# The last product of the softmax division, moved from VectorE to GpSimd

## The chip, the cores and the metric

The kernel runs on one core of a Trainium2 chip. The metric is the device time of one execution in microseconds, the median of several runs. The engines are named as in the profile: PE is TensorE, DVE VectorE, ACT ScalarE, POOL GpSimd, SP the engine that issues most transfers.

## The reference

Eight sequences of 64 image and 128 text tokens, 192 wide, pass through a patch embedding and two blocks, all in float32. What matters here, cut:

```python
h = concat([tok(x), txt])
# block "attn": windowed causal softmax attention and linear attention side by side, then an MLP
attn = softmax(where(mask, -10000, q k^T * scale));  ao = (attn @ v) @ attn_proj_w + attn_proj_b
num = q2 . cumsum(k2 v2);  den = q2 . cumsum(k2) + 1e-4;  so = ln((num / den) @ ssm_out_w + ssm_out_b)
x2 = x + (ao + so) @ out_w + out_b;  x2 + gelu(ln(x2) @ mlp_w1 + mlp_b1) @ mlp_w2 + mlp_b2
# block "ffn": causal softmax attention, then 8 experts, the 2 best of each token
x = x + softmax(q k^T / 4) @ v @ proj_w + proj_b
x = x + moe(ln(x))
```

Each of the three attentions has 12 heads of 16 and ends in a division: the product of weights and values over the sum of the weights.

## The kernel before

**Streams and turns.** The eight sequences are four pairs. Two streams, x and y, take one pair each, in two turns, u = 0 and u = 1. A stream has its own buffers (suffix `_x` or `_y`) and half of PSUM. One turn is a list of steps, phase "a" (embedding, softmax attention with window, linear attention, MLP) and phase "f" (ffn block up to the router's logits). After both turns come routing, the experts and the sum of their rows.

**What sets the order.** The string WOVEN says, letter by letter, whose step comes next. `all_turns(eng, parts)` walks it once for each engine and issues that engine's part of each step, so every engine's queue has the same order of steps, and each engine works through its own queue strictly in turn. Between the engines stand semaphore waits: `need(eng, name, i, k)`.

**A softmax layer**, for three groups g of four heads: S (scores on PE, their maximum on DVE), R (the maxima are turned on PE, and `with_max` on DVE, line 1054, adds them to q), then ST and V for each g. ST: turned scores on PE, exponential on ACT (line 898). V: values on PE, copy from PSUM to `OT[:, g, :]` on ACT (line 844), then `divided` on DVE: transpose of OT into `rec` (line 1066), reciprocal of the sums (line 1069), transpose back (line 1071), product OT x rec in place (line 1074). Buffer `rec` is one for each stream, so `divided` waits at its start until the product of the group before is done (semaphore `OT`). After the third group PE multiplies OT with the projection: `a_proj` in the attn block, `f_proj` in the ffn block, each waiting for all three products.

**The linear attention** uses the same `divided` for its groups (step sV), but its product is already on POOL (line 1402). Its first step, sqkv, has on DVE L1084 (input in PSUM), L1087 (`e_ssm` and `r_ssm`, both in SBUF) and a shuffle (L1091).

**POOL's queue** holds, besides that product: the reciprocal roots of the norms (`rstd`, line 1350), two sums in the step lnm, scatters of token rows in the second turn (`early_rows`: for the stream y one at each of S, ST, sST and sV), and `f_ln2`. That part is issued as one block at step ln2 of the ffn block: the root (L1348, L1350), the sum `hx_all` (L1371), a wait for DVE's three `xhat` (line 1024, step ln2x), and the copy of xhat to `xh_all` (L1374).

**Order around the ends of the ffn layers** in WOVEN. First turn: x V2, y V0, y ST1, x fproj, x ln2, y V1, y ST2, x ln2x, x x2T, x logit, y V2, x h0, x ln0 (next turn), y fproj. Second turn: x V2, y V1, y ST2, x fproj, x ln2, y V2, x ln2x, y fproj, y ln2, x x2T.

Of the kernel before, what the change touches and what calls it, by code (L numbers as in the profile page):

```python
# [22 lines left out]
ALU = mybir.AluOpType  # L23
# [65 lines left out]
def build(nc, d, out):  # L89
    ctx = ExitStack()  # L90
    with ctx:
# [6 lines left out]
        SEM, PER = {}, {}  # L98
# [6 lines left out]
        def need(eng, name, i, k=None):  # L105

            eng.wait_ge(SEM[name], i * PER[name] + (PER[name] if k is None else k))
# [64 lines left out]
        LAYERS = ("attn", "ssm", "ffn")  # L172
# [31 lines left out]
                sem(f"{n}_ln_{s}", per)  # L204
            return c

        ON_POOL = ("ssm",)

        def norms(c):

# [20 lines left out]
        def nth(uses, which, u):  # L231
            return len(uses) * u + uses.index(which)
# [105 lines left out]
        def first_to(c, step):  # L338

            k = turn_steps.index(step)  # L340
            place = [[i for i, w in enumerate(WOVEN) if w == n][k] for n in "xy"]
            return place[c.index] == min(place)

        def all_turns(eng, parts):

            at = {w: iter([(u, *step) for u in range(TURNS) for step in turn_steps]) for w in "xy"}
            for w in WOVEN:
                u, ph, name, g = next(at[w])
                if (ph, name) in parts:
                    parts[ph, name](phases[w + ph], u, g)  # L350
# [641 lines left out]
        def _(dve):  # L992
# [57 lines left out]
            def with_max(c, u, _):  # L1050

                need(dve, f"{c.n}_R_ps", use(c, u))
                for g in range(GROUPS):
                    dve.scalar_tensor_tensor(out=c.qT[:, g, :], in0=c.qT[:, g, :], scalar=q_rows[:, 0:1],
                                             in1=c.ps[:, 3, 0:COLS], op0=ALU.mult, op1=ALU.add)\
                       .then_inc(SEM[f"{c.n}_qmax"], 1)

            def divided(c, layer, u, g):

                n = c.n  # L1060
                i = nth(LAYERS, layer, u)
                need(dve, f"{n}_O", i, g + 1)
                if g or i:
                    need(dve, f"{n}_OT", i, g)
                o = c.OT[:, g, :]
                dve.transpose(c.rec[:], o).then_inc(SEM[f"{n}_div"], 1)  # L1066
                need(dve, f"{n}_div", i, 3 * g + 1)
                total = c.rec[:].rearrange("p (n e) -> p n e", e=32)[:, :, HD]
                dve.reciprocal(c.rr[:], total).then_inc(SEM[f"{n}_div"], 1)
                need(dve, f"{n}_div", i, 3 * g + 2)  # L1070
                dve.transpose(c.rec[:], c.rr[:].unsqueeze(2).to_broadcast([P, GH * TILES, 32])).then_inc(SEM[f"{n}_div"], 1)  # L1071
                need(dve, f"{n}_div", i, 3 * g + 3)
                if layer not in ON_POOL:
                    dve.tensor_tensor(o, o, c.rec[:], ALU.mult).then_inc(SEM[f"{n}_OT"], 1)

            def V(c, u, g):
                divided(c, c.w, u, g)
# [26 lines left out]
            def a_sV(c, u, g):  # L1104
                divided(c, "ssm", u, g)
# [190 lines left out]
            for p in range(PAIRS):  # L1296
                dve.wait_ge(gat[p], 16)
                for k, done_ in enumerate(("ymid", "yout")):
                    for t in range(TILES):
                        n = TILES * p + t  # L1300
# [9 lines left out]
        def _(pool):  # L1310
# [65 lines left out]
            def scatter(n, k, j):  # L1376

                p, t = n // TILES, n % TILES
                pool.indirect_dma_start(out=xb_dram, out_offset=bass.IndirectOffsetOnAxis(ap=R.sidx[:, p, t, k:k + 1], axis=0),  # L1379
                                        in_=xh_all[:, p, t, :], in_offset=None).then_inc(scat[j], 16)  # L1380

            def early_rows(k, start):

                def part(c, u, g):
                    if u == 1 and not first_to(c, ("f", "logit", 0)):
                        if k == 1 and start + g == 0:
                            for w in (X, Y):
                                need(pool, f"{w.n}_xh", 0)
                            pool.wait_ge(SEM["ids"], 1)
                            pool.wait_ge(SEM["slots"], 1)  # L1390
                        if k == 0 and start + g == 0:
                            pool.wait_ge(scat[0], 16 * AT_ONCE)
                            pool.wait_ge(SEM["ids"], 2)
                        scatter(start + g, k, 0)
                return part

            late_rows = early_rows(0, TILES)

            def a_sV(c, u, g):
                i = nth(LAYERS, "ssm", u)  # L1400
                need(pool, f"{c.n}_div", i, 3 * g + 3)
                pool.tensor_tensor(c.OT[:, g, :], c.OT[:, g, :], c.rec[:], ALU.mult).then_inc(SEM[f"{c.n}_OT"], 1)  # L1402
                late_rows(c, u, g)

            all_turns(pool, {
                ("a", "S"): early_rows(1, 0), ("a", "ST"): early_rows(1, TILES),
                ("a", "sST"): early_rows(0, 0), ("a", "sV"): a_sV,
                ("a", "ln0"): rstd("a0"), ("a", "so"): rstd("so"), ("a", "lnm"): a_lnm,
                ("f", "ln0"): rstd("f0"), ("f", "ln2"): f_ln2,
# [129 lines left out]
```

## Time and profile before

| | us |
|---|---|
| median of 3 runs | 674.32 (668.84 to 676.16) |
| profiled execution | 675.05 |
| its span | 673.3 |
| PE busy | 557.0 |
| DVE busy | 300.5 |
| ACT busy | 179.8 |
| POOL busy | 132.6 |

By stage: both turns take from 0 to about 484 us of the span, the routing until 514, the experts until 655, the last sum and the stores the rest. A softmax layer's steps lie from about 30 to 90, 170 to 235, 250 to 330 and 415 to 476 us. The granted TensorE clock is 0.879 of full speed on average; in this kernel it stands at one of two levels, 1.2 or 2.4 GHz (0.5 or 1.0).

Rows of the timeline give the start, the duration, the engine and line, and in brackets how long the engine had been idle and what released it. Several equal instructions in a row are one row (x3). PE is the matmuls, PEld the weight loads.

### The profile page before, as it was taken

Reading aid. Unit: us, or ns where it says so; the run is one execution under the profiler, and the core shown is the slowest. Engines: PE = TensorE matmul, PEld = TensorE weight load, DVE = VectorE, ACT = ScalarE, POOL = GpSimd, SP = SyncE. Lnnn points to the kernel's source line nnn. Section 1 sums busy time; section 2 is a strip of 40 time slices with the busy share of each in tenths; the row PEclk is TensorE's granted clock in tenths of the full one; section 3 lists DMA queues with packets and bytes.
Section 4 is the critical chain, followed back from the end, with each engine's and each line's share of the span. In section 5 each row is a group of like instructions: output and inputs, shape, how many; then the busy total and the mean of one; then the engine's idle time right before and its main releaser. Section 6 shows DMA issues by size and latency. Waiting matters only on the chain.

```text
span 673.3 us, 11596 instructions
## 1 busy us (share of the span) xinstructions
PE 557.0 (83%) x4952; PEld 367.5 (55%) x4952; DVE 300.5 (45%) x770; ACT 179.8 (27%) x283; POOL 132.6 (20%) x203
## 2 busy tenths in 40 slices
PE   6897988699997869989888799887603999999980
PEld 5554555566654656545456467544601666666650
DVE  1466576743666456465485453656330111111104
ACT  1423431123333213134220224233100322222220
POOL 5100011421100133100024231001251222222230
PEclk9799996799999669699677799999655999999995
DMA  8690000000000000000000002400012244444206
GB/s 234 165 341 3 2 1 2 1 0 1 1 2 2 13 12 19 19 2 1 2 7 25 7 0 54 100 3 1 1 47 68 72 121 112 120 118 119 80 23 216
DMA packets 39314, 35.66 MB, mean 53 GB/s; under 512 B 12790, under 2 KB 33501, under 8 KB 39263
## 3 DMA queue, kind: packets, MB, share of 16 engines
q1 hardware_dynamic: 36574, 29.59, 15.7%
q0 software_dynamic: 2688, 5.33, 2.6%
q8 instruction: 39, 0.64, 0.4%
q14 instruction: 13, 0.10, 0.0%
HBM read 23.08 MB, written 11.82 MB: 52 GB/s over the span
## 4 chain that ended last, share of the span: by engine, by line
PE 70%; DVE 16%; ACT 5%; DMA 3%; issue 3%; POOL 2%; DVEq 0%; POOLq 0%; SPq 0%; ACTq 0%
PE ps_y L499 36%; PE ps_x L499 31%; DVE negm_y L1046 2%; DVE negm_x L1046 2%; PE ps_x L516 1%; DVE xhat_x L1024 1%; DVE work_y L1100 1%; DVE g_work_x L1303 1%; DVE xhat_y L1024 1%; DMA xb_rows<-xh_all,r_sidx 1%; DVE work_x L1100 1%; PE ps_y L510 1%; POOL xb_rows L1379 1%; PE ps_x L510 1%; DVE st_y L1005 1%
## 5 line engine op out<-in xcount | busy, mean ns | idle before, releaser
L1286 DVE TENSOR_TENSOR work_y<-ps_y,b_pj 120x192 f32<-120x192 f32 x32 | 11.4, 358 | 125.0 <-PE ps_y L499 125.0
L499 PE MATMUL ps_y<-work_y 16*64 16x64 f32 (+5 forms) x960 | 38.8, 322 | 4.2 <-ACT OT_y L906 3.0
L499 PE MATMUL ps_x<-work_x 16*64 16x64 f32 (+5 forms) x960 | 38.8, 321 | 2.3 <-ACT OT_x L906 1.5
L975 ACT ACTIVATE work_x<-ps_x,b_fc 128x480 f32<-128x480 f32 x32 | 19.4, 658 | 75.6 <-PE ps_x L499 75.6
L499 PEld LDWEIGHTS ps_y<-work_y 16*64 16x64 f32 (+3 forms) x960 | 25.4, 164 | 22.0 <-issue 14.6
L499 PEld LDWEIGHTS ps_x<-work_x 16*64 16x64 f32 (+3 forms) x960 | 25.5, 164 | 19.5 <-issue 16.1
L1402 POOL TENSOR_TENSOR OT_x<-OT_x,rec_x 128x384 f32<-128x384 f32 x6 | 6.0, 995 | 151.2 <-DVE rec_x L1071 151.2
L1434 POOL DMA_INDIRECT home_rows<-work_y,home x32 | 32.0, 1001 | 8.5 <-issue 8.5
L499 PE MATMUL ps_y<-w_tok,work_x 128*120 128x192 f32 x192 | 32.0, 326 | 0.0
L499 PE MATMUL ps_y<-w_m,work_x 128*120 128x192 f32 x192 | 31.9, 326 | 0.0
L499 PEld LDWEIGHTS ps_y<-w_tok,work_x 128*120 128x120 f32 x192 | 31.0, 183 | 0.7 <-issue 0.7
L499 PEld LDWEIGHTS ps_y<-w_m,work_x 128*120 128x120 f32 x192 | 31.1, 183 | 0.0
L1379 POOL DMA_INDIRECT xb_rows<-xh_all,r_sidx x24 | 23.6, 985 | 32.2 <-DVE r_sidx L1206 19.1
L516 PE MATMUL ps_x<-identf,work_y 120*128 120x120 f32 x64 | 9.1, 290 | 24.6 <-DMA work_y<-xb_rows 24.6
L1432 POOL TENSOR_TENSOR pool_carrier<-eps 128x1 f32<-128x1 f32 x32 | 5.9, 186 | 101.0 <-DVE work_y L1286 100.3
L499 PE MATMUL ps_x<-g_work_y,w_fc 128*128 128x480 f32 (+1 forms) x64 | 24.2, 622 | 1.3 <-ACT g_work_y L933 1.3
L516 PEld LDWEIGHTS ps_x<-identf,work_y 120*128 120x128 f32 x64 | 7.2, 152 | 29.6 <-issue 29.6
L1348 POOL TENSOR_TENSOR ve_x<-mv_x,eps 128x3 f32<-128x3 f32 x10 | 1.9, 191 | 108.2 <-DVE mv_x L1009 108.2
L499 PE MATMUL ps_x<-g_work_y,w_m 128*128 128x480 f32 (+1 forms) x64 | 22.6, 597 | 0.0
L499 PE MATMUL ps_y<-work_y,V_y 64*32 64x192 f32 (+1 forms) x384 | 17.4, 376 | 5.2 <-DVE work_y L1100 3.5
L898 ACT ACTIVATE work_x<-ps_x 128x1792 f32<-128x1792 f32 x8 | 13.3, 1665 | 30.8 <-PE ps_x L499 30.8
L1066 DVE STREAM_TRANSPOSE rec_x<-OT_x 128x384 f32<-128x384 f32 x18 | 10.3, 574 | 25.0 <-ACT OT_x L844 14.3
(291 smaller groups left out, 1121.7 us busy)
## 6 DMA issues: line engine op xcount, KB each, us to landing
xb_rows<-hx_all SPq DMA_DIRECT2D x10, 289.5 KB, 5.9
work_y<-xb_rows SPq DMA_DIRECT2D x8, 361.9 KB, 5.7
home_rows<-hx_all SPq DMA_DIRECT2D x8, 288.0 KB, 5.9
w_m<-e_pj_dram SPq DMA_DIRECT2D x4, 576.0 KB, 4.5
w_tok<-e_pj_dram SPq DMA_DIRECT2D x4, 576.0 KB, 3.9
w_fc<-e_fc_dram SPq DMA_DIRECT2D x8, 144.0 KB, 2.3
w_m<-e_fc_dram SPq DMA_DIRECT2D x8, 144.0 KB, 2.3
work_x<-home_rows SPq DMA_DIRECT2D x2, 576.0 KB, 4.9
```

The costliest lines, as they stand in the source:

```text
L499: return pe.matmul(out_, lhsT, rhs, start=start, stop=stop, skip_group_check=skip)
L510: last = pe.transpose(tile_cols(c.ps[0:HALF, s, 0:COLS], t), c.xhat[:, t, s * HALF:(s + 1) * HALF], identf[:])
L516: return [pe.transpose(ps[:, s, at], rows[:, s * P // 2:s * P // 2 + P], identf[0:n, 0:n]) for s in range(2)]
L898: act.activation(c.PT[g % 2][:], c.ps[:, :, 0:W_FULL], ACT.Exp).then_inc(SEM[f"{c.n}_P"], 1)
L975: act.activation(heT[:, m, :], ps[:, 0:CAP], ACT.Gelu, bias=b_fc[j][:, m:m + 1]).then_inc(SEM[n + "he"], 1)
L1024: dve.tensor_scalar(c.norms[name].dst(t), c.norms[name].src(t), c.mv[:, t, 0:1], rs[:, t:t + 1], ALU.subtract, ALU.mult).then_inc(SEM[f"{c ...
L1046: dve.tensor_reduce(c.negm[:, 1:3, :, HD + g].rearrange("p t h -> p h t"), c.ps[:, :, IMG:W_Q].rearrange("p h (t k) -> p h t k", t=2), AX, ...
L1066: dve.transpose(c.rec[:], o).then_inc(SEM[f"{n}_div"], 1)
L1100: dve.tensor_tensor(c.PT[g % 2][:], c.ps[:, :, 0:W_FULL], keep01[:].unsqueeze(1).to_broadcast([P, GH, W_FULL]), ALU.mult)\
L1286: dve.tensor_tensor(ob[j][:, t, :], Y.ps[0:SLOTS, 2 + t % 2, 0:D], b_pj[j][0:SLOTS, :], ALU.add)\
L1379: pool.indirect_dma_start(out=xb_dram, out_offset=bass.IndirectOffsetOnAxis(ap=R.sidx[:, p, t, k:k + 1], axis=0), in_=xh_all[:, p, t, :], ...
L1434: pool.indirect_dma_start(out=home_dram, out_offset=bass.IndirectOffsetOnAxis(ap=home[j][:, t:t + 1], axis=0), in_=ob[j][:, t, :], in_offs ...
```

## The change

In the two softmax layers too, DVE's `divided` ends with the transpose back, and POOL does the product. POOL gets a part for step V in both phases, which waits for the third `div` count and increments `OT`; the linear attention's part uses the same function. 24 products of 128x384 float32 change the engine (2 streams, 2 turns, 2 layers, 3 groups). No buffer, transfer or order of steps changes.

```diff
-        ON_POOL = ("ssm",)
@@ DVE, divided
                 need(dve, f"{n}_div", i, 3 * g + 3)
-                if layer not in ON_POOL:
-                    dve.tensor_tensor(o, o, c.rec[:], ALU.mult).then_inc(SEM[f"{n}_OT"], 1)
@@ POOL
+            def divided(c, layer, u, g):
+                need(pool, f"{c.n}_div", nth(LAYERS, layer, u), 3 * g + 3)
+                pool.tensor_tensor(c.OT[:, g, :], c.OT[:, g, :], c.rec[:], ALU.mult).then_inc(SEM[f"{c.n}_OT"], 1)
+
+            def V(c, u, g):
+                divided(c, c.w, u, g)
+
             def a_sV(c, u, g):
-                i = nth(LAYERS, "ssm", u)
-                need(pool, f"{c.n}_div", i, 3 * g + 3)
-                pool.tensor_tensor(c.OT[:, g, :], c.OT[:, g, :], c.rec[:], ALU.mult).then_inc(SEM[f"{c.n}_OT"], 1)
+                divided(c, "ssm", u, g)
                 late_rows(c, u, g)
             all_turns(pool, {
+                ("a", "V"): V, ("f", "V"): V,
```

## Rows read from the trace of the kernel before

**Rows 1.** The page: busy time by engine, and the chain's shares by engine.

```profile
PE 557.0 (83%) x4952; PEld 367.5 (55%) x4952; DVE 300.5 (45%) x770; ACT 179.8 (27%) x283; POOL 132.6 (20%) x203
...
PE 70%; DVE 16%; ACT 5%; DMA 3%; issue 3%; POOL 2%; DVEq 0%; POOLq 0%; SPq 0%; ACTq 0%
```

**Rows 2.** Line 1074: min/median/max ns; who waited for it (us, times).

```profile
L1074 DVE TENSOR_TENSOR OT_y<-OT_y,rec_y x12: 557/558/1468, 72.2 to 468.9; 128x384 f32<-128x384 f32 x12
...
  PE ps_y L499: 3.6, 1
  PE ps_x L499: 1.5, 2
```

**Rows 3.** Timeline beside POOL's products of the linear attention, first turn.

```profile
95.73 1.00 POOL L1402 TENSOR_TENSOR OT_x<-OT_x,rec_x 128x384 f32<-128x384 f32 x1 [6.08 <-DVE rec_x L1071]
96.28 0.86 DVE L1087 SCALAR_TENSOR_TENSOR work_y<-g_work_y 128x384 f32<-128x384 f32 x1
...
125.67 0.36 DVE L1118 TENSOR_TENSOR x_x<-ps_x,xln_x 128x192 f32<-128x192 f32 x1
125.72 1.00 POOL L1402 TENSOR_TENSOR OT_y<-OT_y,rec_y 128x384 f32<-128x384 f32 x1 [6.35 <-DVE rec_y L1071]
```

**Rows 4.** Timeline, x's attention projection, first turn.

```profile
64.23 0.56 DVE L1074 TENSOR_TENSOR OT_x<-OT_x,rec_x 128x384 f32<-128x384 f32 x1
...
64.93 4.08 PE L499 MATMUL ps_x<-OT_x,w_proj_attn 128*96 128x384 f32 x12 [0.80 <-DVE OT_x L1074]
```

**Rows 5.** Timeline, y's attention projection, first turn.

```profile
86.61 0.56 DVE L1074 TENSOR_TENSOR OT_y<-OT_y,rec_y 128x384 f32<-128x384 f32 x1
...
88.31 4.11 PE L499 MATMUL ps_y<-OT_y,w_proj_attn 128*96 128x384 f32 x12
```

**Rows 6.** Timeline, x's ffn projection, second turn.

```profile
462.57 3.19 PE L499 MATMUL ps_x<-w_proj_ffn,OT_x 128*128 128x192 f32 x18
```

**Rows 7.** Timeline, y's last product in the second turn and its ffn projection.

```profile
468.59 1.40 POOL L1371 TENSOR_TENSOR hx_all<-x_x,h_x 128x576 f32<-128x576 f32 x1
468.94 1.46 DVE L1074 TENSOR_TENSOR OT_y<-OT_y,rec_y 128x384 f32<-128x384 f32 x1
...
470.46 5.83 PE L499 MATMUL ps_y<-w_proj_ffn,OT_y 128*128 128x192 f32 x18 [3.63 <-DVE OT_y L1074]
471.34 0.67 POOL L1374 COPY xh_all<-xhat_x 128x576 f32<-128x576 f32 x1 [1.35 <-DVE xhat_x L1024]
```

**Rows 8.** Timeline, y's norm after it: hx_all and xhat_y side by side.

```profile
479.14 1.41 POOL L1371 TENSOR_TENSOR hx_all<-x_y,h_y 128x576 f32<-128x576 f32 x1
479.22 2.02 DVE L1024 TENSOR_SCALAR xhat_y<-x_y,mv_y,rs_y 128x192 f32<-128x192 f32 x3 [1.27 <-POOL rs_y L1350]
```

**Rows 9.** Timeline, step R of y in the ffn layer, second turn.

```profile
446.19 1.66 DVE L1054 SCALAR_TENSOR_TENSOR work_y<-work_y,q_rows,ps_y 128x384 f32<-128x384 f32 x3
...
447.91 0.93 PE L499 MATMUL ps_y<-mask_t_full,identb 128*128 128x448 bf16 x4 [1.06 <-DVE work_y L1054]
```

**Rows 10.** Timeline, y's product beside hx_all in the first ffn turn.

```profile
220.35 1.40 POOL L1371 TENSOR_TENSOR hx_all<-x_x,h_x 128x576 f32<-128x576 f32 x1
220.70 1.47 DVE L1074 TENSOR_TENSOR OT_y<-OT_y,rec_y 128x384 f32<-128x384 f32 x1
...
222.09 0.95 DVE L1024 TENSOR_SCALAR xhat_x<-x_x,mv_x,rs_x 128x192 f32<-128x192 f32 x3
```

**Rows 11.** Timeline, x's last sqkv group behind y's product, first turn.

```profile
79.46 0.56 DVE L1074 TENSOR_TENSOR OT_y<-OT_y,rec_y 128x384 f32<-128x384 f32 x1
...
80.52 0.56 DVE L1087 SCALAR_TENSOR_TENSOR work_x<-g_work_x 128x384 f32<-128x384 f32 x1
...
81.81 1.24 PE L499 MATMUL ps_x<-work_x 16*64 16x192 f32 x32 [0.39 <-issue]
```

**Rows 12.** Stretches of both ffn projections, second turn: busy us of PE, PEld, DVE, ACT, POOL; clock, DMA.

```profile
462.50:465.70 3.20, 3.20 (x27) 2.91 (x20) 1.30 (x4) 1.67 (x1) 0.00 (x0) 1.00 0.00 0
...
470.00:476.30 6.30, 5.84 (x20) 5.81 (x21) 1.99 (x6) 0.00 (x0) 0.67 (x1) 0.53 0.00 0
```

## The prediction

> **What bounds the kernel now.** The page comes first: PE is busy 83% of the span and holds 70% of the chain that ended last, DVE 45% and 16% [rows 1]. So the kernel is a chain of PE work with short stays on DVE, and a product taken from DVE is worth something only at the places where PE, or a later step of the chain, stands waiting for it. How many such places there are is told by the view of line 1074: 24 products of 0.56 us, and PE waits for them three times in all, twice at ps_x (1.5 us together) and once at ps_y (3.6 us) [rows 2]. The last view is the timeline around those places, and around the two kinds of places where DVE goes straight from the product to something PE waits for.
>
> **What is removed and added.** Removed from DVE: 24 products (2 streams, 2 turns, 2 softmax layers, 3 groups), 24 x 0.56 = 13.4 us of busy time. In a packed queue one is worth 0.47 us, since the next instruction starts that long after it. Added to POOL: the same 24; POOL's product of the same shape in the linear attention takes 1.00 us [rows 3], 24.0 us in all, on an engine that is busy 20% of the span [rows 1]. So one product itself is 0.44 us later when its turn is free, plus 0.05 for the hand-over: behind the transpose that ends rec_y, DVE's own next instruction started at 125.67 and POOL's product at 125.72 [rows 3]. POOL works in the same woven order as DVE, so what matters too is what stands ahead of each product in POOL's queue. No DMA is added or removed; in the second turn six scatters which POOL issued in one burst now stand between products, the last of them ten steps of WOVEN ahead of the wait for them, so I cost them at nothing.
>
> **Products whose result is waited for.** Sixteen are groups 0 and 1 of their layer: only DVE's next group of the same stream waits for them, several us later. Eight are the last of a layer, with a projection behind them.
> - x's attention projection, in both turns. PE idled 0.80 us and began 0.70 us after DVE's product started at 64.23 [rows 4]. POOL would start at 64.28 and end at 65.28, and PE begin 0.14 later, as today, at 65.42: +0.49 us, twice, +0.98.
> - y's attention projection: DVE's product started at 86.61, PE took the projection up at 88.31 straight from other work [rows 5]. POOL would end at 86.66 + 1.00 = 87.66: hidden by 0.65 us. x's ffn projection also starts with no idle time [rows 6], and y's in the first turn has h0 of the next turn ahead of it on PE. These five I take as 0; had none of them any cover it would be 5 x 0.49 = 2.4 us, the upper bound.
> - y's ffn projection in the second turn, the 3.6 us wait. This is the dear one. In WOVEN the order is x ln2, y V2, x ln2x. On POOL, f_ln2 of x is one block: reciprocal root, the 1.40 us sum hx_all at 468.59, then a wait for DVE's xhat_x, then the 0.67 us copy [rows 7]. Today y's product runs on DVE ahead of xhat_x. Changed, it stands in POOL's queue behind the whole block, although rec_y has been ready since 468.9. Worked out: hx_all ends at 469.99. DVE goes straight to xhat_x, which is held until hx_all ends, as in the sister place, where three of them ended at 481.24, 0.69 us after POOL's sum ended at 480.55 [rows 8]. So xhat_x ends at 470.68, the copy runs 470.74 to 471.41, the product 471.51 to 472.51, PE starts at 472.57 where it started at 470.46 [rows 7]: +2.1 us. All that is left of the front (y's norm, logits, routing) hangs on it.
>
> The same block sits ahead of y V1 in the first turn (WOVEN: x ln2, y V1, y ST2, x ln2x). There nobody needs y's OT for some 10 us, so it costs nothing.
>
> **Places where DVE comes free earlier.**
> - R of y in the ffn layer, both turns: with_max starts right behind x's product (446.19), and PE waits for it 1.06 us (one of two such places) [rows 9]. Gain 0.47 each, -0.94. In the attention layer DVE idles before that step anyway: no gain.
> - xhat_x in the first ffn turn: y's product took 1.47 us, held by POOL's hx_all from 220.35 on, and xhat_x ran 222.09 to 223.04 [rows 10]. Changed, xhat_x is held instead, and ends 0.69 us after 221.75, at 222.44: -0.6.
> - x's sqkv, last group, both turns: DVE goes from y's product to L1084 and L1087, and PE has 0.39 us of idle before the step fed by them [rows 11]. Most of the 0.47 is lost, though, since POOL's product (79.51 to 80.51) now runs beside L1087, which reads two SBUF tiles. What that does is in the trace: beside POOL's product from 95.73 to 96.73, L1087 took 0.86 us instead of 0.56 and ended 0.41 us after POOL [rows 3]. So L1087 ends at 80.92 instead of 81.08: -0.16, twice, -0.32.
>
> Does POOL's product also hold back the other DVE work? An instruction with one input in PSUM is untouched: L1118, from 125.67, took 0.36 us and was over at 126.03, in the middle of POOL's product of 125.72 to 126.72 [rows 3]. with_max is of that kind. Were it held all the same, the two gains of 0.47 would turn into losses of 1.05 - 0.47 = 0.58 each: 2 x (0.47 + 0.58) = +2.1 us against the sum, kept as a bound.
>
> **A rule against this change.** A POOL product costs 1.00 us where DVE takes 0.56, 1.8 times as much, and the sum above goes by these rows [rows 2, 3]. The Trainium skill, "GPSIMD Engine Reference", section 4.1 "Engine selection", says not to put elementwise work with two inputs on GpSimd, about twice as slow. By its factor a product would be an estimated 1.1 us, and the three waited-for products would make the sum 0.3 us worse; this trace is a little kinder.
>
> **Sum.** +0.98 +2.1 -0.94 -0.6 -0.32 = +1.2 us. The profiled execution took 675.05 us (span 673.3, 1.75 around it), so its counterpart is 676.3. It lies 0.7 above the median of 674.32, so against the median: 675.5 us.
>
> **The clock.** What the sum leaves out is TensorE's clock. Between 470.0 and 476.3 the grant was 0.53, so nearly all at the lower level of 1.2 GHz, after PE had idled 3.6 us; the 18 matmuls of the projection took 5.83 us there, against 3.19 us for 18 of the same shape at the full 2.4 GHz [rows 6, 7, 12]. If the full clock comes back at the same instant as today, the late projection runs its second half fast: by 475.9 it has done 3.3 of 5.83, the rest takes 2.5 x 3.19 / 5.83 = 1.4, ending at 477.3 instead of 476.3. The stall is then worth 1.0 rather than 2.1, and the sum is +0.1. I take the full stall, since a later start gives the clock no reason to be early.
>
> **Rivals.**
> - *The stall is absorbed* (674.32 + 0.1 = 674.4; 674.32 + 1.2 - 2.1 = 673.4 if POOL got y's product out ahead of the block, so that only the gains and the x projections are left). For it: the clock's return. Against: nothing in POOL's code lets the product past the block. 17%.
> - *Slower, by the clock.* PE's waits grow from 0.80 to 1.3 us ahead of x's attention projection, from 3.6 to 5.7 us ahead of y's. If these tip the clock to its lower level over the projection in both turns, 12 matmuls that took 4.08 us [rows 4] take 4.08 x 5.83 / 3.19 = 7.5, +3.4 each, so 675.5 + 6.8 = 682.3. Against: that stretch is dense, and the PE waits of 1.06 us [rows 9] have not been followed by a slow stretch in the next projection [rows 6]. It decides (over 681.1) once two stretches of about 6 us of full-speed work each are lost. 11%.
> - *Faster, by the clock.* DVE's earlier xhat_x may spare the slow stretch behind it, about 9 us of slow PE work in the first ffn turn; at full speed that is 9 x (1 - 3.19 / 5.83) = 4.1 us less, 671.4. Over 1% needs two such stretches. 8%.
> - *The forecast*, 675.5, by itself from 674.6 (a little of the stall absorbed) to 680.0 (the 2.4 of uncovered projections and the 2.1 of with_max on top): 64%.
>
> **Chances.** Two executions of this kernel differ by 1%, so 1% is about what a measurement can tell from no change. Faster by over 1% (under 667.6): 4%, from half of the faster rival. Slower by over 1% (over 681.1): 9%, most of the slower rival. Within: 87%. Range: 671.0, just below the faster rival's time, to 680.0, the sum with both upper bounds; the slower rival and half of the faster one are left out, 15%.
>
> **What would show it.** Right, if in the changed trace POOL's product of OT_y near the end of the second ffn layer sits behind the copy of xh_all, DVE's rec_y long done, and PE's ps_y projection waits for POOL some 5 to 6 us; if x's attention projection starts 0.5 us later after the transpose; if with_max starts right behind the transpose and keeps 1.66 us for its three; if L1087 of x rises to about 0.9 us in places. Wrong, if with_max gets longer, if other projections show waits on POOL, if DVE waits for OT ahead of a transpose, or if the time is set by stretches at the lower clock that only one of the traces has.

## The result, and the profile after

| | before | after |
|---|---|---|
| median of 19 runs | 674.89 (668.44 to 677.55) | 664.92 (660.08 to 667.30) |
| profiled execution | 675.05 | 664.54 |
| its span | 673.3 | 662.7 |
| mean granted TensorE clock | 0.879 | 0.893 |

Times are in us. The changed kernel takes 0.9863 of the time before, with a 95% interval of 0.9835 to 0.9891: about 10 us faster, where 1.2 us slower was forecast. (The ratios here and below leave out executions that took over 1.5% more than the same kernel's fastest; where a kernel has two groups of times, both are told.)

The page of the changed kernel, its busy times and the chain's shares, which answer to [rows 1]:

```profile
PE 547.7 (83%) x4952; PEld 360.0 (54%) x4952; DVE 289.0 (44%) x746; ACT 179.7 (27%) x283; POOL 156.6 (24%) x227
...
PE 70%; DVE 16%; ACT 5%; DMA 3%; issue 3%; POOL 3%; DVEq 0%; POOLq 0%; SPq 0%; ACTq 0%
```

24 products moved: 24 instructions fewer on DVE, 24 more on POOL, 11.5 us less and 24.0 us more of busy time. The line to stop at is PE's. It runs the same 4952 matmuls and is busy 9.3 us less. No instruction of PE was changed, but its mean granted clock went from 0.879 to 0.893.

**The touched places.** The view of the line of POOL's product (L1398 now), which answers to [rows 2]: duration of each group, and who waited for it.

```profile
L1398 POOL TENSOR_TENSOR OT_x<-OT_x,rec_x x18: 986/997/1005, 50.6 to 448.8; 128x384 f32<-128x384 f32 x18
L1398 POOL TENSOR_TENSOR OT_y<-OT_y,rec_y x18: 983/994/1003, 70.2 to 459.5; 128x384 f32<-128x384 f32 x18
...
  PE ps_y L498: 5.6, 1
...
  PE ps_x L498: 2.5, 2
```

PE waits for the product at the same three places as before: 2.5 us instead of 1.5 at the two attention projections of x, 5.6 instead of 3.6 at the late ffn projection of y. The timeline of the changed kernel around the touched places:

```profile
61.73 0.99 POOL L1398 TENSOR_TENSOR OT_x<-OT_x,rec_x 128x384 f32<-128x384 f32 x1 [4.22 <-DVE rec_x L1070]
62.86 1.50 PE L498 MATMUL ps_x<-OT_x,w_proj_attn 128*96 128x384 f32 x4 [1.27 <-POOL OT_x L1398]
...
77.44 1.00 POOL L1398 TENSOR_TENSOR OT_y<-OT_y,rec_y 128x384 f32<-128x384 f32 x1 [6.20 <-DVE rec_y L1070]
77.99 0.87 DVE L1084 SCALAR_TENSOR_TENSOR work_x<-g_work_x 128x384 f32<-128x384 f32 x1
79.59 0.58 PE L498 MATMUL ps_x<-work_x 16*64 16x192 f32 x16 [0.24 <-issue]
...
202.27 1.66 DVE L1053 SCALAR_TENSOR_TENSOR work_y<-work_y,q_rows,ps_y 128x384 f32<-128x384 f32 x3
202.32 1.00 POOL L1398 TENSOR_TENSOR OT_x<-OT_x,rec_x 128x384 f32<-128x384 f32 x1 [4.91 <-DVE rec_x L1070]
203.99 0.93 PE L498 MATMUL ps_y<-mask_t_full,identb 128*128 128x448 bf16 x4 [0.59 <-DVE work_y L1053]
...
217.71 1.40 POOL L1368 TENSOR_TENSOR hx_all<-x_x,h_x 128x576 f32<-128x576 f32 x1
218.06 1.75 DVE L1023 TENSOR_SCALAR xhat_x<-x_x,mv_x,rs_x 128x192 f32<-128x192 f32 x3
219.28 1.22 PE L509 MATMUL ps_x<-identf,xhat_x 128*96 128x128 f32 x6 [0.59 <-DVE xhat_x L1023]
...
297.23 4.11 PE L498 MATMUL ps_x<-OT_x,w_proj_attn 128*96 128x384 f32 x12 [1.18 <-POOL OT_x L1398]
...
456.45 0.58 DVE L1070 STREAM_TRANSPOSE rec_y<-rr_y 128x384 f32<-128x384 f32 x1
456.71 1.40 POOL L1368 TENSOR_TENSOR hx_all<-x_x,h_x 128x576 f32<-128x576 f32 x1
457.06 1.74 DVE L1023 TENSOR_SCALAR xhat_x<-x_x,mv_x,rs_x 128x192 f32<-128x192 f32 x3
458.87 0.66 POOL L1371 COPY xh_all<-xhat_x 128x576 f32<-128x576 f32 x1 [0.76 <-DVE xhat_x L1023]
459.50 0.98 POOL L1398 TENSOR_TENSOR OT_y<-OT_y,rec_y 128x384 f32<-128x384 f32 x1
460.54 4.57 PE L498 MATMUL ps_y<-w_proj_ffn,OT_y 128*128 128x192 f32 x18 [5.59 <-POOL OT_y L1398]
```

Nearly all of what the prediction said of these places is there. with_max (L1053) keeps 1.66 us for three with POOL's product beside it, while L1084 (L1087 before), with two inputs in SBUF, goes from 0.56 to 0.87 us. The last product stands behind the copy of xh_all, with its rec_y done at 457.03.

**The rest.** Take the same PE instruction in both traces and subtract its start before from its start after. This difference, the shift, tells where time was won by then:

| at, in before's trace | shift | what lies between this row and the one above |
|---|---|---|
| 16 | −2.8 | y's first projection at the start runs at full clock |
| 60 | −2.6 | |
| 66 | −2.1 | +0.5, x's attention projection (predicted) |
| 200 | −2.3 | |
| 208 | −2.7 | −0.4, with_max (predicted) |
| 223.4 | −3.2 | −0.6, xhat_x (predicted) |
| 232 | −5.5 | **−2.3**, the stretch behind the first ffn layer |
| 304 | −5.2 | +0.5, x's attention projection (predicted), and −0.2 |
| 321 | −5.2 | |
| 385 | −14.2 | **−9.0**, between 321 and 385 us |
| 436 | −14.2 | |
| 445 | −11.4 | **+2.8**, a stretch that is new at the lower clock |
| 460 | −11.9 | −0.5, with_max (predicted) |
| 471 | −9.9 | +2.0, y's late ffn projection (predicted) |
| 476.4 | −11.2 | −1.3, that projection itself ran faster |
| 650 | −10.2 | +1.0, in the routing |

The three large steps in bold lie where the change has no instruction on PE's path. The windows of PE alone show what happens there. Columns: stretch, length, PE's busy time, its instructions, its granted clock, DMA share, GB/s. The kernel before:

```profile
222.00:237.00 15.00, 13.70 (x82) 0.66 0.05 14
...
220.00:316.00 96.00, 84.18 (x813) 0.80 0.04 11
316.00:384.00 68.00, 56.17 (x570) 0.75 0.03 10
420.00:450.00 30.00, 25.73 (x386) 1.00 0.27 65
```

The kernel after (the first window moved by the 3 us of the shift):

```profile
219.00:234.00 15.00, 11.01 (x82) 0.89 0.06 14
...
220.00:316.00 96.00, 84.01 (x866) 0.84 0.04 12
316.00:384.00 68.00, 57.41 (x554) 0.87 0.03 10
420.00:450.00 30.00, 24.61 (x436) 0.89 0.01 2
```

The clock has two levels, 0.5 and 1.0, so a window's mean tells how long it stood at the lower: (1 − 0.66) / 0.5 x 15 = 10.2 us before against 3.3 us after behind the first ffn layer, (1 − 0.75) / 0.5 x 68 = 34.0 us against 17.7 us between 316 and 384, and 0 against 6.6 us between 420 and 450. A microsecond spent at the lower level costs 1 − 3.19 / 5.83 = 0.45 us by the two projections of [rows 6, 7]: 3.1 and 7.4 us won and 3.0 us given back, beside measured steps of 2.3, 9.0 and 2.8. Over the whole span the lower level goes from (1 − 0.879) / 0.5 x 673.3 = 163 us to 142 us, 21 us fewer, worth 9.5 us, and PE is busy 9.3 us less.

The large step holds more than matmuls that ran faster. Taken between the same two instructions (at 321 and 385 us before), PE is busy 6.7 us less and idle 2.3 us less. Nearly all of the idle time is three waits for DVE, none of them for a moved product: 0.87, 1.07 and 1.25 us before, 0.21, 0.67 and 0.19 us after. The first and the third in the kernel before:

```profile
346.78 1.58 PE L499 MATMUL ps_y<-work_y,V_y 128*32 128x128 f32 x24 [0.87 <-DVE work_y L1100]
...
374.06 0.44 PE L516 MATMUL ps_x<-identf,xhat_x 128*128 128x128 f32 x2 [1.25 <-DVE xhat_x L1024]
```

and in the changed kernel:

```profile
338.90 1.59 PE L498 MATMUL ps_y<-work_y,V_y 128*32 128x128 f32 x24 [0.21 <-DVE work_y L1097]
...
362.83 0.44 PE L515 MATMUL ps_x<-identf,xhat_x 128*128 128x128 f32 x2 [0.19 <-DVE xhat_x L1023]
```

These waits go with the place of the slow stretches, not with the relief of DVE: the seven traces below with a clock of 0.87 between 316 and 384 us have the short ones (0.11 to 0.24, 0.62 to 0.69, 0.18 to 0.23), the three with x's last attention product back on DVE and a clock of 0.77 have 0.87 to 0.88, 1.07 and 1.22, though 21 or 22 of the 24 products are off DVE there. So the question of the experiments was whether the change causes this, and by which of its products.

### The profile page after: what moved, and what is told of

The parts are those of the page before. It is cut to its first block, busy times and chain, and to the rows that moved or that the text cites. A ratio compares the mean times of both kernels' runs of the same rounds, so it can differ in the third digit from the quotient of the medians.

```text
span 662.7 us, 11610 instructions
## 1 busy us (share of the span) xinstructions
PE 547.7 (83%) x4952; PEld 360.0 (54%) x4952; DVE 289.0 (44%) x746; ACT 179.7 (27%) x283; POOL 156.6 (24%) x227
## 4 chain that ended last, share of the span: by engine, by line
PE 70%; DVE 16%; ACT 5%; DMA 3%; issue 3%; POOL 3%; DVEq 0%; POOLq 0%; SPq 0%; ACTq 0%
PE ps_y L498 36%; PE ps_x L498 31%; DVE negm_x L1045 2%; DVE negm_y L1045 2%; DVE xhat_x L1023 2%; PE ps_x L515 1%; DVE work_y L1097 1%; DVE g_work_x L1300 1%; DVE xhat_y L1023 1%; DMA xb_rows<-xh_all,r_sidx 1%; DVE work_x L1097 1%; POOL xb_rows L1376 1%; PE ps_y L509 1%; ACT work_y L897 1%; DVE st_y L1004 1%
## 5 line engine op out<-in xcount | busy, mean ns | idle before, releaser
L1283 DVE TENSOR_TENSOR work_y<-ps_y,b_pj 120x192 f32<-120x192 f32 x32 | 11.4, 358 | 126.1 <-PE ps_y L498 126.1
L1398 POOL TENSOR_TENSOR OT_x<-OT_x,rec_x 128x384 f32<-128x384 f32 x18 | 17.9, 997 | 179.6 <-DVE rec_x L1070 179.6
L1376 POOL DMA_INDIRECT xb_rows<-xh_all,r_sidx x24 | 24.1, 1005 | 31.6 <-DVE r_sidx L1203 19.0
L1398 POOL TENSOR_TENSOR OT_y<-OT_y,rec_y 128x384 f32<-128x384 f32 x18 | 17.9, 994 | 56.3 <-DVE rec_y L1070 56.3
L1045 DVE TENSOR_REDUCE negm_y<-ps_y 128x8 f32<-128x1536 f32 x12 | 21.0, 1749 | 0.0
```

Source lines behind the costliest of these rows:

```text
L1045: dve.tensor_reduce(c.negm[:, 1:3, :, HD + g].rearrange("p t h -> p h t"), c.ps[:, :, IMG:W_Q].rearrange("p h (t k) -> p h t k", t=2), AX, ...
L1283: dve.tensor_tensor(ob[j][:, t, :], Y.ps[0:SLOTS, 2 + t % 2, 0:D], b_pj[j][0:SLOTS, :], ALU.add)\
```

## The experiments

In all variants of the changed kernel a condition says which products POOL does; DVE does the others as before:

```diff
+        def on_pool(c, layer, u, g):
+            return <the condition>
@@ DVE, divided
+                if not on_pool(c, layer, u, g):
+                    dve.tensor_tensor(o, o, c.rec[:], ALU.mult).then_inc(SEM[f"{n}_OT"], 1)
@@ POOL, divided
+                if not on_pool(c, layer, u, g):
+                    return
```

### The same two kernels again

The changed kernel with no edit:

> The changed kernel once more, unchanged, for a second trace. Theory (clock): against the kernel before, the waits that the change touches sum to about 0 us (two attention projections +0.47 each, two with_max -0.47 each, xhat_x -0.59, y's last projection +2.0, sqkv -0.2); all the rest of the 10 us is PE work that ran at 2.4 GHz instead of 1.2 GHz in stretches which the change does not touch. Then this trace shows the same touched waits to 0.1 us, but other slow stretches, and a ratio near 0.986. Rival (DVE relief): some 10 us are waits that shrank; then the same waits are short again and the slow stretches lie where they lay.

665.58 us (665.23 to 667.20, 6 runs); ratio to the kernel before 0.9892, 0.9844 to 0.9941. Its shift has the same steps as the first trace of the change, −2.3 behind the first ffn layer and −9.0 between 321 and 385, and ends at −7.5. What is missing is the start. The timeline's row of y's first projection in the kernel before:

```profile
11.07 4.17 PE L499 MATMUL ps_y<-w_tok,xT_in_y 128*128 128x192 f32 x12
```

in the changed kernel:

```profile
10.18 2.22 PE L498 MATMUL ps_y<-w_tok,xT_in_y 128*128 128x192 f32 x12
```

and in the changed kernel again:

```profile
11.07 4.21 PE L498 MATMUL ps_y<-w_tok,xT_in_y 128*128 128x192 f32 x12
```

So 2.8 us of the first trace's gain are chance of that execution: the same kernel shows 2.22 us and 4.21 us for the same 12 matmuls. The expectation of other slow stretches was wrong: the steps behind 220 us came again, in both traces of the changed kernel.

The kernel before with no edit:

> The kernel before once more, for a second trace and as the measure of how far two sets of runs of one kernel lie apart. Every theory: ratio 1.000 within 0.004. Clock theory adds: PE's waits at the touched places are those of the first trace to 0.1 us (0.80, 1.06, 1.18, 3.63), and the slow stretches of the second turn's attn block (34 us of them in the first trace, about 18 in the changed kernel's two traces) lie again near 322, 346, 363 and 377 us.

673.29 us (668.60 to 676.94, 12 runs), ratio 0.9998. Its shift against the first trace of before is flat, between −0.4 and −0.8 us from 16 us on, so these two executions have the same slow stretches. Both stand at a mean clock of 0.879; executions of this kernel at other clocks exist (below), and none of them was traced.

### One part of the change alone

The products of the attention layers only (condition `layer != "ffn"`):

> Product on POOL in the attn block's softmax layer and the linear attention only; the ffn layer's product stays on DVE. Touched waits by my sum: +0.47 twice at x's attention projection, -0.2 twice in sqkv, so +0.6 us, 1.001 of the kernel before. If the gain were relief of DVE in the attention layers, half of it would be here, ratio about 0.993. If it is the clock by chance of timing, anything from 0.985 to 1.01 and not the half.

668.09 us (662.70 to 670.68, 12 runs), ratio 0.9908, 0.9869 to 0.9947. Between 321 and 385 its shift falls by 8.9 us, all of the large step; at 304 it stood at −0.6.

The products of the ffn layers only (condition `layer != "attn"`):

> Product on POOL in the ffn layer and the linear attention only. Touched waits: -0.47 twice at with_max, -0.59 at xhat_x, +2.0 at y's last projection, so +0.5 us. Clock theory: the ffn layer's first turn is where the changed trace kept 2.4 GHz from 223 to 230 us (2.3 us) because PE's waits ahead of it are shorter; this one should keep most of the gain, ratio 0.986 to 0.993. Relief theory: half of it, 0.993.

670.77 us (664.66 to 673.70, 12 runs), ratio 0.9976, 0.9936 to 1.0017: no difference that these runs can tell, where 0.986 to 0.993 was expected. Its profiled execution (666.09 us, one of three under 667; nine took 669.03 to 673.70) has slow stretches at other places than either kernel, so no step can be set beside the ones above.

Half of each, the first ffn turn only (`layer == "ssm" or (layer, u) == ("ffn", 0)`) and the second attention turn only (`layer == "ssm" or (layer, u) == ("attn", 1)`):

> Only the six products of the first ffn turn (and the linear attention's) on POOL. Waits touched: with_max of y -0.47, xhat_x -0.59, nothing added: -1.06 us, ratio 0.9984 by waits alone. Clock theory: PE's two shorter waits also leave the stretch after x's norm (223 to 234 us, 10.2 us slow in both traces of the kernel before, 3.4 us in the changed kernel's) shorter, worth 2 to 3 us more: ratio 0.994 to 0.996. It tells whether this slow stretch belongs to those waits.

> Only the six products of the second turn's attn layer (and the linear attention's) on POOL. Waits: +0.48 at x's projection, -0.15 in sqkv: +0.3 us, ratio 1.0005 by waits alone. Clock theory: the slow stretches behind it (34 us in both traces of the kernel before, 17 us in three of four traces with the attn layer on POOL) shrink again, 5 to 6 us less: ratio 0.991 to 0.995.

The first: 669.12 us (662.50 to 672.64, 6 runs), ratio 0.9873, 0.9809 to 0.9936, of the plain medians 0.9924. The second: 670.53 us (667.53 to 675.27, 12 runs), ratio 0.9962, 0.9922 to 1.0002. Both medians are lower, by 5.1 and 3.7 us. The first rests on six executions that spread over 10 us, and the second is inconclusive by its interval and above the 0.991 to 0.995 expected, so the times don't tell how the gain is shared out. The traces say more than the times. Windows of the first ffn turn only:

```profile
219.00:234.00 15.00, 11.01 (x82) 0.89 0.05 14
...
316.00:384.00 68.00, 56.71 (x489) 0.75 0.03 10
```

Windows of the second attention turn only:

```profile
316.00:384.00 68.00, 57.99 (x611) 0.87 0.04 12
```

Each half has its own stretch shortened, in one trace each. With the first ffn turn's products on POOL the stretch behind that layer goes from 10.2 to 3.3 us and the one between 316 and 384 keeps its 34 us; with the second attention turn's, the latter goes to 17.7 us (a shift of −1.65 at 321 and −10.6 at 385).

### The waits that the change makes longer

y's last product in the second ffn turn back on DVE (condition `(layer, u, g, c.n) != ("ffn", 1, 2, "y")`), measured on two chips:

> As the changed kernel, but y's last product of the second turn (ffn, group 2) stays on DVE, ahead of xhat_x. Both theories: PE's wait ahead of y's last projection falls from 5.6 to 3.6 us, so 2.0 us less there; of these the clock takes back up to 1.1, since the late projection ran its second half at 2.4 GHz. Expected 1 to 2 us below the changed kernel, ratio 0.984.

> The best version so far (changed kernel, y's last product of the second ffn turn on DVE), once more against the kernel before: 662.6 to 664 us, ratio 0.984; PE's wait ahead of y's last projection 3.6 us; slow clock between 316 and 384 us 17 us.

662.98 us (662.64 to 663.78, 6 runs), ratio 0.9857, and 662.51 us (660.35 to 663.85, 4 runs), ratio 0.9836, 0.9771 to 0.9900. The timeline of the first:

```profile
459.11 4.83 PE L501 MATMUL ps_y<-w_proj_ffn,OT_y 128*128 128x192 f32 x18 [3.63 <-DVE OT_y L1076]
```

The wait is 3.63 us again, as in [rows 7], and the median lies about 2 us under that of the change (664.92, 665.58). The slow stretches up to there are those of the changed kernel, so the two can be compared at this place: from the instruction at 460 us to the end of the projection it is 1.65 us shorter, 1.96 of wait less 0.3 of a projection that ran a little faster behind the longer wait (4.57 against 4.83 us). This version has the lowest median of those measured.

x's last attention product back on DVE (`(layer, g, c.n) != ("attn", 2, "x")`), which takes away the two waits that grew by 0.5 us; and the same together with y's:

> The changed kernel, but x's last product of the attn layer stays on DVE in both turns, so PE's wait ahead of x's attention projection is 0.80 us again and not 1.27. If only waits count: 0.94 us faster than the changed kernel, ratio 0.985. If that wait's timing is what brought the shorter slow stretches: they come back and the kernel is slower than the changed one, ratio 0.990 to 0.997.

> The changed kernel with the three products that PE waits for left on DVE (x's last of the attn layer, both turns, and y's last of the second ffn turn). By the waits alone it is the best of all: 2.9 us below the changed kernel, ratio 0.982. If the clock decides: like the run before this one, less 1 to 2 us.

By waits, the second should be the best of all. It was not: 669.89 us (659.81, 660.68, and four from 668.98 to 671.21), though 659.81 is the shortest execution of all. x's product alone on DVE gave two groups of times with nothing between: 662.16, 662.70, 663.01 and 663.20 against 673.97, 674.11 and 674.33, the last of them the profiled one. To see one trace of each kind, the same kernel was run twice more:

> The changed kernel with x's last attn product on DVE, once more for a trace: its executions took 662 to 663 us or 674 us, and the one trace so far is of the long kind (slow clock over 31 us between 316 and 384 us). Clock theory: an execution of the short kind has the same PE waits to 0.1 us and 17 us of slow clock there. Any other theory needs waits that differ.

> As the run before it, a third trace of the same kernel: short kind with 17 us of slow clock between 316 and 384 us, or long kind with about 31.

674.46 and 662.50 us. The timeline and PE's windows of the one that took 674.46:

```profile
299.15 4.11 PE L501 MATMUL ps_x<-OT_x,w_proj_attn 128*96 128x384 f32 x12 [0.70 <-DVE OT_x L1076]
...
316.00:384.00 68.00, 56.59 (x547) 0.77 0.04 12
```

and of the one that took 662.50:

```profile
296.26 4.11 PE L501 MATMUL ps_x<-OT_x,w_proj_attn 128*96 128x384 f32 x12 [0.70 <-DVE OT_x L1076]
...
316.00:384.00 68.00, 56.31 (x541) 0.92 0.03 10
```

One program, the same wait of 0.70 us ahead of x's projection, and 12 us between them. Between 316 and 384 us the one stands 31 us at the lower clock, the other 11 us, and 9 of the 12 us arise there (their shift against each other goes from −2.9 at 316 to −12.1 at 385). The expectation of 17 us for the short kind was wrong. The two also differ before: the short one gains 2.4 us at the start, then has slow stretches at 85 and 204 us that the long one lacks. Up to 334 us they are those of the trace of the ffn products only, so that odd pattern isn't tied to that kernel.

Then the wait put back without the move: x's product on DVE, with three useless transposes ahead of it.

```diff
+                if (layer, g, n) == ("attn", 2, "x"):
+                    for k in range(3):
+                        dve.transpose(pad[:, k, :], identf[:])
```

> The changed kernel with x's last attn product on DVE and three useless transposes (about 0.5 us) ahead of it. The run without the transposes had two times, 662 to 663 us and 674 us. By waits alone: 1 us more than that one. Clock theory: PE's wait ahead of x's projection is 1.2 to 1.3 us as in the changed kernel, and that timing alone keeps the 674 us executions away: all executions between 660 and 668 us, ratio 0.986.

```profile
298.05 4.11 PE L502 MATMUL ps_x<-OT_x,w_proj_attn 128*96 128x384 f32 x12 [1.28 <-DVE OT_x L1079]
...
316.00:384.00 68.00, 57.21 (x561) 0.87 0.03 10
```

664.46 us (660.90 to 666.66, 6 runs). PE waits 1.28 us again, the window shows the changed kernel's 0.87, and no execution is long: 4 of 9 without the added wait, 0 of 6 with it. That is not much: at 4 of 9, six without a long one would come by chance in 3 of 100 cases.

### The wait without the change

The same three transposes in the kernel before, then six:

> The kernel before with work added and nothing taken away: DVE does three useless 128x128 transposes (about 0.5 us) ahead of its own product for x's last group in the attn layer, both turns. POOL is not touched. PE's wait ahead of x's attention projection must grow by about 0.5 us twice, as in the changed kernel. If only waits count: 1 us slower, ratio 1.0015. If the timing of that wait is what shortens the slow-clock stretches (the run with the attn layer alone on POOL was 0.991 although its waits sum to +0.6 us): faster than before, ratio 0.990 to 0.995.

> The kernel before with six useless transposes (about 1.0 us) ahead of x's last attn product in both turns instead of three. By waits alone 2 us slower than before, ratio 1.003; with the three it was 0.996, not slower. Clock theory: the effect does not grow with the added wait, anything between 0.99 and 1.005; above 1.003 would mean that the pad has a price of its own again.

Nothing is taken off DVE here, 0.70 us of work is added to it in each turn, and PE waits longer. The timeline and windows of the kernel with three:

```profile
300.82 0.70 DVE L1076 STREAM_TRANSPOSE pad<-identf 128x128 f32<-128x128 f32 x3
302.02 4.11 PE L500 MATMUL ps_x<-OT_x,w_proj_attn 128*96 128x384 f32 x12 [1.28 <-DVE OT_x L1078]
...
316.00:384.00 68.00, 56.23 (x577) 0.80 0.03 10
```

670.89 us (665.33 to 675.58, 12 runs), ratio 0.9961, 0.9918 to 1.0005. The median is 3 us lower, and the interval just holds no change, so neither faster nor slower is shown for this added work on the critical path. The trace is of the longest execution (675.58); five took 674.96 to 675.58 and seven 665.33 to 671.15, and none of the seven was traced.

With six it was slower: 678.10 us (675.47 to 680.39), ratio 1.0049, 1.0022 to 1.0076, with 0.77 in the same window. By waits 1.003 was expected, and more would mean that the added work has a price of its own. The timeline shows one in the first turn:

```profile
66.22 5.78 PE L500 MATMUL ps_x<-OT_x,w_proj_attn 128*96 128x384 f32 x12 [1.96 <-DVE OT_x L1078]
```

Behind a wait of 1.96 us x's projection runs in part at the lower level, 5.78 us where it took 4.08 [rows 4], and the stretches behind it move too: the shift grows from 0.1 us at 60 to 6.8 at 200. Behind 1.27 us (the change) and 1.37 us (three transposes) it stayed at the full clock.

Over all 17 traces the wait ahead of x's projection in the second turn and the clock between 316 and 384 us stand so: seven have 1.18 to 1.28 us and 0.87, all with the other products of that turn's attention on POOL; eight have 0.70 us and 0.75, 0.77, 0.82 or 0.92, with those products on either engine; the two that add transposes to the kernel before have 1.28 us and 0.80, 1.86 us and 0.77. So in the executions traced a wait of that length alone doesn't bring the change's 0.87, and neither do the other products alone.

### All executions, by their clock

Each execution has its mean granted clock beside its time. The 23 runs of the kernel before beside which the first variants were measured fall into groups:

| granted clock | runs | us |
|---|---|---|
| 0.873 to 0.874 | 4 | 676.27 to 678.05 |
| 0.878 to 0.879 | 11 | 672.15 to 676.58 |
| 0.889 | 8 | 668.15 to 669.11 |

In the other three sets of this kernel, measured beside the later variants, the last group came in 10 of 53 runs.

The changed kernel had 0.899 to 0.901 in 3 of 19 (660.08 to 660.91) and 0.890 to 0.894 in 16 (663.93 to 667.30). Over 134 executions of the changed kernel, all variants and the kernel before run anew, time and clock go together with a correlation of −0.94, 0.73 us for 0.001 of clock. The step from 0.879 to 0.893 is then worth 10.2 us, about the whole result. (This alone names no cause: it says that time and clock move together.) The kernels differ in how often each pattern occurs: 0.889 in 8 of those 23 executions of the kernel before, 0.890 or more in every one of the change.

## Why the prediction was wrong

- **What bounds the kernel: right.** PE waits for the moved products at the three places named, and nowhere else.
- **x's attention projection: right.** +0.98 predicted. The waits went from 0.80 to 1.27 and from 0.70 to 1.18 us: +0.95.
- **The five covered projections at 0: right.** None of them shows a wait for POOL.
- **y's late ffn projection: right in the wait, too dear in its price.** +2.1 predicted, 3.63 to 5.59 us: +1.96. The product stands behind the copy, as worked out. The projection then took 4.57 us instead of 5.83, so against the kernel before only 0.7 of the stall was left. But the later start didn't bring that: with the product on DVE it took 4.83 us, and in the variant with x's product on DVE behind three transposes, after the same wait for POOL, 6.13:

```profile
461.32 6.13 PE L502 MATMUL ps_y<-w_proj_ffn,OT_y 128*128 128x192 f32 x18 [5.60 <-POOL OT_y L1408]
```

The prediction weighed two cases, a return of the full clock at the same instant as before and the full stall; where the slow stretch ends differs from variant to variant, and neither case holds for all.
- **with_max: right.** −0.94 predicted, twice 1.06 to 0.59 us: −0.94. Its length stayed at 1.66 us beside POOL's product, so the bound of +2.1 fell away. The Trainium skill, "SBUF — State Buffer", section "Who interferes with whom", has this split: a DVE instruction with two SBUF inputs contends with GpSimd's reads, one with at most one does not, unless it runs in a 2-port mode. The trace agrees: 0.87 us for L1084, 1.66 us unchanged for with_max. xhat_x, one input in SBUF, was held (1.75 us for three); in which mode it ran no run shows.
- **xhat_x: right.** −0.6 predicted, 1.18 to 0.59 us ahead of the transposes: −0.59. (PE's next wait, for ACT, grew from 0.76 to 1.09 us; the step of −2.3 has that in it.)
- **x's sqkv: right.** −0.32 predicted, 0.39 to 0.24 us twice: −0.3. L1084 took the 0.87 us expected of it.
- **The sum: right for the waits.** +0.95 + 1.96 − 0.94 − 0.59 − 0.3 = +1.1 us, against +1.2.
- **The clock: this is the step that failed.** The text began "What the sum leaves out is TensorE's clock" and then took it up only where PE waits longer, at the two projections. The missing term is −11.6 us in the profiled execution (−10.5 − 1.1) and about −9 without the start's chance: eight times the sum of all waits. PE's busy time is 9.3 of it, and 2.1 are the three waits for DVE between 321 and 385 us, which go with the slow stretches. The rival "Faster, by the clock" had the right sign and the right first place, behind the first ffn turn. It sized that place at 4.1 us from 9 us of slow work; 6.9 of the 10.2 us went, for 2.3 us of shift. It didn't see the second place between 316 and 384 us, worth 9.0, and with 8% it was held far too small. The outcome beyond 1% had 4%.
- **"Slower, by the clock"**, with 11%, had the wrong size of wait for its mechanism. PE's waits grew to 1.3 and 1.2 us, and the projections behind them stayed at full clock (4.11 us in the second turn); what followed later got faster. At 1.96 us, with six transposes, the projection did slow down, by 1.7 us.
- **"Two executions of this kernel differ by 1%"** was in the text, and used only as noise. The 668.84 and 676.16 us of one program were the sign that something other than waits moves this kernel by as much as any change here could. Whoever can't say what makes that spread can't give 87% to "within 1%".

**What is shown and what is open.** Shown: the gain is time at the full clock (9.3 us less of PE's busy time for the same matmuls) and three waits that go with it; the first ffn turn's products shorten the stretch behind that layer, and the second attention turn's the one between 316 and 384 us, each alone, in one trace each. x's last attention product has a part of its own in the second: back on DVE, with PE's wait at 0.70 us, it had 31 us at the lower clock in two of three traces, and with the wait made 1.28 us by useless work it had 17.7 in its one trace, and no long execution in six. That part isn't relief of DVE, since that last kernel gave DVE more to do than the one without the wait. Whether the other products act through DVE's relief or through the waits is not shown. Open: why a wait some 20 us ahead of a stretch decides how long the clock stays low in it; why the same added wait in the kernel before reaches only 0.80 where the change reaches 0.87, so which of the other products it needs beside it; why two executions of one program take different patterns; and whether the odd pattern of the ffn-only kernel is its usual one. Six to twelve runs of a kernel with two groups of times also leave the shares of these groups loose.

## What to carry to other kernels

Where PE alternates between two clock levels within a kernel (here some 110 of the first 484 us at the lower), half a microsecond in one wait can go with much more: here a stretch of 68 us stood 31 us or 17.7 us at the lower level. So a sum over waits gives the waits and not the time: give such a forecast a range at least as wide as the spread between executions of one kernel, on both sides. Look at the granted clock of each execution before explaining a difference; two variants are compared by the clock patterns that they take and how often, which wants a dozen runs and more than one trace of each. And of the waits themselves the working by rows held to 0.15 us, so it stays the right way to choose between variants that keep the same pattern: y's last product on DVE was worth about the 2 us that its wait showed.

## What the runs showed of the hardware

- One program, PE's wait of 0.70 us ahead of x's projection in both, 662.50 and 674.46 us, at mean clocks of 0.898 and 0.882. PE was busy 545.2 us for its 4952 matmuls in the one and 556.6 us in the other, 11.4 of the 12 us.
- 0.70 us of useless DVE work ahead of a projection, twice, left the kernel before at 0.9961 of its time (0.9918 to 1.0005); twice as much took it to 1.0049.
- The same 12 matmuls took 4.08 us behind a wait of 0.80 us in the kernel before and 5.78 us behind one of 1.96 us in the kernel with six transposes.
- The level of the clock at the start varies between executions of one kernel: 12 matmuls at about 11 us took 4.21 us or 2.22 us.
- The 18 matmuls of y's late projection took 4.57 us in two traces and 6.12 or 6.13 us in four others behind the same 5.6 us of waiting, 5.83 or 4.83 us behind 3.63 us.
- POOL's product took 983 to 1005 ns in all 36 places; DVE's instruction with two SBUF inputs beside it 0.87 instead of 0.56 us, and three xhat that began beside POOL's hx_all 1.75 us.
